# Block transposes on VectorE and plain copies in place of TensorE transposes for the feed-forward input

## The chip, the cores and the metric

One Trainium2 chip, all 8 cores. Each core holds one half of the 128-row slots of one of the four sequences. The metric is the device time of the slowest core, in microseconds (us).

## The reference

The shapes are x (4, 4096, 1024), weight (1024, 1024), 8 experts of rank 16. Cut to what is computed:

```python
xn = _layernorm(x)
out = _gelu(xn)
out_norm = out / max(norm(out), 1e-12)
ema_sim = einsum('btd,d->bt', out_norm, ema_norm)
sim_mat = einsum('btd,bsd->bts', out_norm, out_norm)
seq_sim = max over s < t of sim_mat        # row 0: ema_sim
familiarity = w_seq * seq_sim + (1.0 - w_seq) * ema_sim
gate = 1.0 - alpha + alpha * exp(-tau * familiarity)
x = x + out * gate[..., None]
z = _layernorm(x)
g = softmax(z @ gate_w.T)
t = einsum('nh,erh->ner', z, lora_U)
y = x + z @ weight.T + (1 / R) * einsum('ne,eor,ner->no', g, lora_V, t)
```

## The kernel before

A core works through 16 slots of 128 of its own rows (s = 0) and 128 of its partner's rows (s = 1). The normalised keys of both are transposed by TensorE into `ptr`, copied to `kT`, and each own slot is multiplied with all keys before it in steps of 512 columns (`similarity`); VectorE takes the maxima. The gate follows from them, then h, its layer norm z, and the feed-forward part of the slot: z is transposed by TensorE into the same bank `ptr`, copied to `z2T` (two buffers), and enters `lora_gate`, `base` and, after the softmax, `lora_out`. Every engine runs a fixed list of calls with semaphores between them; the list of TensorE interleaves the similarity steps of later slots with the feed-forward part of earlier ones. SyncE issues the loads of x and the stores of y in a list of its own.

Of the kernel before, what the change touches and what calls it, by code (L numbers as in the profile page):

```python
# [43 lines left out]
def build_program():  # L44
# [21 lines left out]
    kT = sb("kT", [128, NCHUNK, T], BF16)  # L66
# [7 lines left out]
    z2T = sb("z2T", [128, 2, NCHUNK, 128], BF16)  # L74
# [53 lines left out]
    lsg = sb("lsg", [128, 1], F32)  # L128
    lmg = sb("lmg", [128, 1], F32)
    lt = sb("lt", [128, 2], F32)  # L130
    lvx = sb("lvx", [128, 1], F32)
    lvg = sb("lvg", [128, 1], F32)
    lxg = sb("lxg", [128, 1], F32)
    lc = sb("lc", [128, 1], F32)
    lc2 = sb("lc2", [128, 1], F32)
    lq = sb("lq", [128, 1], F32)
# [236 lines left out]
    def pe_program(e):
# [114 lines left out]
        def base_half(o):  # L488
# [3 lines left out]
            for c in range(NCHUNK):  # L492
                e.matmul(psb[:, o, :], z2T[:, (NP - 1) % 2, c, :], wTb[:, c, 512 * o:512 * o + 512],  # L493
# [13 lines left out]
        similarity(4, 0, 1); lora_out(0); similarity(4, 1, 0); lora_gate(1); key_transposes(5, 0)
        similarity(4, 1, 1); base(1); key_transposes(5, 1); similarity(5, 0, 0); z_transposes(2)
        gated_transpose(1); similarity(5, 0, 1); lora_gate(2); lora_out(1); key_transposes(6, 0)
        similarity(5, 1, 0); similarity(5, 1, 1); key_transposes(6, 1); base(2); similarity(6, 0, 0)  # L510
        gated_transpose(2); similarity(6, 0, 1); lora_out(2); z_transposes(3); similarity(6, 1, 0)
        similarity(6, 1, 1); lora_gate(3); key_transposes(7, 0); base(3); key_transposes(7, 1)
        similarity(7, 0, 0); z_transposes(4); similarity(7, 0, 1); gated_transpose(3)
        key_transposes(8, 0); similarity(7, 1, 0); lora_gate(4); lora_out(3); key_transposes(8, 1)
        similarity(7, 1, 1); z_transposes(5); similarity(8, 0, 0); similarity(8, 0, 1)
        key_transposes(9, 0); similarity(8, 1, 0); similarity(8, 1, 1); key_transposes(9, 1)
        similarity(8, 2, 0); similarity(8, 2, 1); base(4); key_transposes(10, 0); similarity(9, 0, 0)
        gated_transpose(4); similarity(9, 0, 1); lora_gate(5); key_transposes(10, 1); lora_out(4)
        similarity(9, 1, 0); similarity(9, 1, 1); key_transposes(11, 0); similarity(9, 2, 0); base(5)
        key_transposes(11, 1); similarity(9, 2, 1); similarity(10, 0, 0); gated_transpose(5)  # L520
        z_transposes(6); similarity(10, 0, 1); lora_gate(6); similarity(10, 1, 0); lora_out(5)
        key_transposes(12, 0); similarity(10, 1, 1); similarity(10, 2, 0); key_transposes(12, 1)
        similarity(10, 2, 1); base(6); z_transposes(7); similarity(11, 0, 0); gated_transpose(6)
        z_transposes(8); similarity(11, 0, 1); lora_gate(7); lora_out(6); similarity(11, 1, 0)
        z_transposes(9); base(7); similarity(11, 1, 1); gated_transpose(7); similarity(11, 2, 0)
        lora_gate(8); lora_out(7); similarity(11, 2, 1); similarity(12, 0, 0); key_transposes(13, 0)
# [437 lines left out]
```

## Time and profile before

| what | before |
|---|---|
| time, median of 3 runs | 261.08 us (261.0 to 261.29) |
| time of the profiled execution | 260.52 us |
| its span on the slowest core | 259.0 us (255.5 to 259.0 over the cores) |
| TensorE busy | 222.9 us (86%) |
| VectorE busy | 194.6 us (75%) |
| ScalarE busy | 142.1 us (55%) |
| packets of the queue of SyncE | 7632, 27.2% of 16 engines' time |
| copies ptr to z2T, ScalarE x8 / VectorE x7 | 1012 ns / 681 ns (median) |
| three issues by SyncE with no wait between them begin at | 84.99, 85.42, 85.90 us |

The span is that of the slowest core in one profiled execution; busy times are sums over it, and the engines overlap. A chain of waits is read backwards from the last instruction: it names what each step was released by.

### The profile page before, as it was taken

How to read it: one execution, taken by the hardware profiler on the slowest of the kernel's cores; microseconds unless marked ns; L12 is line 12 of the kernel's file. 1: busy time of each engine (PE TensorE's matmuls, PEld its weight loads, DVE VectorE, ACT ScalarE, POOL GpSimd, SP SyncE). 2: the span in 40 equal slices, each digit the busy share in tenths (PEclk: the TensorE clock that was granted, in tenths of full speed). 3: DMA queues.
4: the chain of work that ended last, by engine and by line, in shares of the span. 5: the costliest groups of instructions: out<-in, count | busy, mean ns of one | idle time of the engine just before them, and what ended most of it. 6: DMA issues, size and time to landing. Idle time of an engine off the chain costs nothing.

```text
span 259.0 us, 5514 instructions; the slowest of 8 cores (255.5 to 259.0 us)
## 1 busy us (share of the span) xinstructions
PE 222.9 (86%) x1618; PEld 127.0 (49%) x1618; DVE 194.6 (75%) x454; ACT 142.1 (55%) x181; POOL 106.1 (41%) x205
## 2 busy tenths in 40 slices
PE   0002478799999999999999999999999999999993
PEld 0002365456575655555655555555564545544441
DVE  0487888999899989999999975967747554484742
ACT  2049898897799899794953529497130110001030
POOL 0396745555756545545273631434122402201400
PEclk9999997999999999999999999999999999999999
DMA  4799999400535712912602020202000101120033
GB/s 113 258 343 178 232 251 244 107 4 38 208 108 221 246 79 84 329 80 82 245 1 84 1 84 0 85 0 84 0 3 0 81 30 54 81 84 0 0 121 127
DMA packets 10174, 28.27 MB, mean 109 GB/s; under 512 B 2720, under 2 KB 2720, under 8 KB 10144
## 3 DMA queue, kind: packets, MB, share of 16 engines
q1 hardware_dynamic: 7632, 25.27, 27.2%
q0 software_dynamic: 2224, 2.64, 7.2%
q8 instruction: 14, 0.23, 0.3%
q14 instruction: 16, 0.13, 0.2%
q10 hardware_dynamic: 288, 0.01, 0.1%
HBM read 22.16 MB, written 8.39 MB: 118 GB/s over the span
## 4 chain that ended last, share of the span: by engine, by line
PE 81%; issue 6%; DMA 3%; DVE 3%; POOL 3%; ACT 1%; DVEq 1%; ACTq 0%; POOLq 0%
PE psq L417 45%; PE psb L459 19%; PE ptr L392 5%; DMA emacb<-emac 3%; PE psf L442 3%; PE ptr L399 2%; PE psb L473 2%; PE psb L493 1%; PE psq L459 1%; PE psq L426 1%; DVE kT L595 1%; DVE st L579 1%; DVE st L578 0%; POOL inv L270 0%; POOL ugb L246 0%
## 5 line engine op out<-in xcount | busy, mean ns | idle before, releaser
L417 PE MATMUL psq<-kT 128*128 128x512 bf16 (+3 forms) x640 | 133.4, 353 | 3.1 <-ACT kT L836 1.8
L417 PEld LDWEIGHTS psq<-kT 128*128 128x128 bf16 x640 | 60.4, 100 | 55.7 <-issue 4.9
L606 DVE TENSOR_REDUCE cmax<-psq 128x1 f32<-128x512 f32 (+3 forms) x80 | 48.2, 604 | 25.7 <-PE psq L417 17.4
L459 PE MATMUL psb<-wTb,z2T 128*128 128x512 bf16 x224 | 50.6, 379 | 0.0
L320 POOL TENSOR_TENSOR lexp<-cE,lsub 128x8 f32<-128x8 f32 x15 | 25.4, 1696 | 51.4 <-DVE lsub L667 51.2
L392 PE MATMUL ptr<-identb,ktok 128*128 128x128 bf16 x256 | 21.4, 232 | 16.9 <-DVE ktok L589 11.0
L459 PEld LDWEIGHTS psb<-wTb,z2T 128*128 128x128 bf16 x224 | 21.4, 98 | 23.5
L815 ACT ACTIVATE gm<-xm,nb,rs 128x1024 f32<-128x1024 f32 x15 | 18.5, 1236 | 22.8 <-DMA y<-gm 10.6
L392 PEld LDWEIGHTS ptr<-identb,ktok 128*128 128x128 bf16 x256 | 17.6, 104 | 21.5 <-issue 18.0
L855 ACT ACTIVATE tgTb<-psf 128x128 bf16<-128x128 f32 x16 | 4.4, 274 | 40.7 <-PE psf L464 40.7
L848 ACT ACTIVATE z2tok<-gm,hnb,hrs 128x1024 bf16<-128x1024 f32 x15 | 18.5, 1234 | 10.9 <-POOL hnb L313 10.9
L815 ACT ACTIVATE go<-xo,nb,rs 128x1024 f32<-128x1024 f32 x16 | 19.7, 1231 | 3.0 <-POOL nb L261 3.0
L421 PE MATMUL psm<-emaf,kT 128*128 128x1 bf16 x128 | 20.8, 173 | 0.0
L646 DVE SCALAR_TENSOR_TENSOR gm<-gm,gate,xm 128x1024 f32<-128x1024 f32 x15 | 19.2, 1279 | 1.0 <-DVE gate L639 0.9
L836 ACT COPY kT<-ptr 128x1024 bf16<-128x1024 bf16 x17 | 17.0, 1003 | 4.4 <-PE ptr L392 4.3
L695 DVE SCALAR_TENSOR_TENSOR gm<-psb,gm 128x1024 f32<-128x1024 f32 x14 | 17.1, 1220 | 1.0 <-PE psb L473 0.9
L823 ACT ACTIVATE junk<-go 128x1024 bf16<-128x1024 f32 x16 | 16.8, 1050 | 0.7
L823 ACT ACTIVATE junk<-gm 128x1024 bf16<-128x1024 f32 x16 | 16.8, 1050 | 0.7
L578 DVE BATCH_NORM_STATS2 st<-xm 128x6 f32<-128x512 f32 x16 | 10.8, 676 | 5.5 <-DMA xm<-x 5.5
L299 POOL TENSOR_TENSOR gx<-cE,gt 128x1 f32<-128x1 f32 x15 | 8.6, 576 | 14.4 <-DVE gt L634 14.4
L303 POOL TENSOR_TENSOR hve<-hmv,ceps 128x1 f32<-128x1 f32 x15 | 3.7, 249 | 24.0 <-DVE hmv L657 24.0
L830 ACT ACTIVATE ktok<-go,inv 128x1024 bf16<-128x1024 f32 x11 | 12.6, 1143 | 1.6 <-POOL inv L294 1.6
(119 smaller groups left out, 314.5 us busy)
## 6 DMA issues: line engine op xcount, KB each, us to landing
xm<-x SPq DMA_DIRECT2D x16, 512.0 KB, 7.5
xo<-x SPq DMA_DIRECT2D x16, 512.0 KB, 8.2
y<-gm SPq DMA_DIRECT2D x15, 512.0 KB, 2.7
wTb<-wt POOLq DMA_DIRECT2D x1, 2048.0 KB, 34.0
y<-gm SPq DMA_DIRECT2D x2, 256.0 KB, 2.1
ugb<-ug POOLq DMA_DIRECT2D x1, 272.0 KB, 13.0
vPb<-vp POOLq DMA_DIRECT2D x1, 256.0 KB, 34.5
identb<-ident SPq DMA_DIRECT2D x1, 32.0 KB, 9.6
```

Source lines behind the costliest of these rows:

```text
L320: e.tensor_tensor(lexp[:, m % 2, :], cE[:, :], lsub[:, m % 2, :], ALU.pow).then_inc(f_ex, 1)
L392: mm = e.transpose(ptr[:, c, :], ktok[:, 2 * (p % 2) + s, 128 * c:128 * c + 128], ident[:, :])
L417: mm = e.matmul(psq[:, n % 3, 0:w], kT[:, c, 128 * m:128 * m + 128], kT[:, c, 2048 * s + 512 * i:2048 * s + 512 * i + w], start=(c == 0), ...
L421: em = e.matmul(psm[:, 0:1], kT[:, c, 128 * m:128 * m + 128], emaf[:, c:c + 1], start=(c == 0), stop=(c == NCHUNK - 1), skip_group_check=True)
L459: e.matmul(ps[:, o, :], z2T[:, m % 2, c, :], wTb[:, c, 512 * o:512 * o + 512], start=(c == 0), stop=False, skip_group_check=True)
L606: e.reduce_max(cmax[:, m, 2 * i + s:2 * i + s + 1], psq[:, n % 3, 0:w], axis=AX.X).then_inc(q_red, 1)
L646: e.scalar_tensor_tensor(hm, hm, gate[:, m:m + 1], xm[:, m % NXM, :], ALU.mult, ALU.add).then_inc(h_up, 1)
L695: e.scalar_tensor_tensor(hm, base_bank(m), 1.0, hm, ALU.bypass, ALU.add).then_inc(f_add, 1)
L815: e.activation(gel(p, s), own(p)[s], AF.Gelu_apprx_tanh, bias=nb[:, p, s:s + 1], scale=rs[:, p, s:s + 1]).then_inc(k_gelu, 1)
L823: e.activation(junk[:, t % 2, :], gel(p, s), AF.Square, accum_out=ss[:, p, s:s + 1]).then_inc(k_sq, 1)
L836: e.copy(kT[:, :, col:col + 128], ptr[:, :, :]).then_inc(k_evac["A"], 1)
L848: e.activation(z2tok[:, m % 2, :], gm[:, m % NXM, :], AF.Identity, bias=hnb[:, m:m + 1], scale=hrs[:, m:m + 1]).then_inc(f_z, 1)
```

## The change

For slots 2 to 14 VectorE transposes z in 32x32 blocks, and SyncE issues 16 copies that put the blocks at their places in z2T. Slots 0, 1 and 15 stay on TensorE, and so do all keys (KB = 16, so that the code for keys by copies is not used). The layouts of z2T and of the partner's keys (now kTo) change, and the lists of calls of all engines are set anew, with another share of the normalisations and evacuations between VectorE and ScalarE. The diff, cut to its core:

```diff
+KB = 16
+ZB = 2
-NORM = "DDDDDAAAAAADDADAAAADAADDDADAAADA"
-EVAC = "DAADDADDDADAAADADAADAAADDDDAAADA"
-ZEVAC = "AAAAADADDDADADD"
+NORM = "DDDDDDAAAAAAAAAAAADAAADAAADAADAD"
+EVAC = "DADADADADADAADDAAADAAADAADDDDAAD"
+ZEVAC = "AA"
...
-    z2T = sb("z2T", [128, 2, NCHUNK, 128], BF16)
+    z2T = sb("z2T", [128, 2, 2, 128, 4], BF16)
+    zbl = sb("zbl", [128, 2, 2, 4, 128], BF16)
...
+    def z_chunk(m, c):
+        return z2T[:, m % 2, c // 4, :, c % 4]
...
     def z_in(m):
+        if m >= ZB:
+            return d_zb[m % 2], 256 * ((m - ZB) // 2 + 1)
         return f_zev[ZEVAC[m]], turn(ZEVAC, m)
...
+        def z_moves(m):
+            e.wait_ge(f_zb, m - ZB + 1)
+            if m >= 2:
+                e.wait_ge(f_out, m - 1)
+            for i in range(4):
+                for j in range(4):
+                    e.dma_start(z2T[32 * j:32 * j + 32, m % 2, :, 32 * i:32 * i + 32, :],
+                                zbl[32 * i:32 * i + 32, m % 2, :, j, :]).then_inc(d_zb[m % 2], 16)
...
+        z_moves(6); load_own(15); load_other(15); store(5); z_moves(7); z_moves(8); store(6); z_moves(9)
+        store(7); z_moves(10); store(8); z_moves(11); store(9); z_moves(12); store(10); z_moves(13)
+        store(11); z_moves(14); store(12); store(13); store(14); store_half(0); store_half(1)
...
-                              kT[:, c, 2048 * s + 512 * i:2048 * s + 512 * i + w], start=(c == 0),
+                keys = kTo[:, 16 * i:16 * i + w // 32, c, :] if s else kT[:, c, 512 * i:512 * i + w]
+                mm = e.matmul(psq[:, n % 3, 0:w], kT[:, c, 128 * m:128 * m + 128], keys, start=(c == 0),
...
-                    e.matmul(ps[:, o, :], z2T[:, m % 2, c, :], wTb[:, c, 512 * o:512 * o + 512],
+                    e.matmul(ps[:, o, :], z_chunk(m, c), wTb[:, c, 512 * o:512 * o + 512],
...
+        key_transposes(14, 0); similarity(12, 3, 0); lora_out(7); similarity(12, 3, 1)
+        key_transposes(14, 1); similarity(13, 0, 0); gated_transpose(8); base(8); lora_gate(9)
         similarity(13, 0, 1); similarity(13, 1, 0); similarity(13, 1, 1); similarity(13, 2, 0)
-        z_transposes(10); similarity(13, 2, 1); lora_gate(10); z_transposes(11); similarity(13, 3, 0)
-        similarity(13, 3, 1); similarity(14, 0, 0); base(9); gated_transpose(10); similarity(14, 0, 1)
-        lora_out(9); similarity(14, 1, 0); lora_gate(11); z_transposes(12); base(10)
-        similarity(14, 1, 1); gated_transpose(11); lora_out(10); similarity(14, 2, 0); lora_gate(12)
-        base(11); similarity(14, 2, 1); lora_out(11); gated_transpose(12); z_transposes(13)
-        similarity(14, 3, 0); base(12); lora_gate(13); lora_out(12); similarity(14, 3, 1)
-        similarity(15, 0, 0); similarity(15, 0, 1); gated_transpose(13); similarity(15, 1, 0)
-        similarity(15, 1, 1); similarity(15, 2, 0); similarity(15, 2, 1); similarity(15, 3, 0)
-        z_transposes(14); similarity(15, 3, 1); lora_gate(14); base(13); lora_out(13); base(14)
-        gated_transpose(14); z_half(0); z_half(1); lora_out(14); lora_gate(15); base_half(0)
+        similarity(13, 2, 1); lora_out(8); gated_transpose(9); similarity(13, 3, 0)
+        similarity(13, 3, 1); key_transposes(15, 0); base(9); key_transposes(15, 1); lora_gate(10)
+        lora_out(9); similarity(14, 0, 0); similarity(14, 0, 1); similarity(14, 1, 0)
+        similarity(14, 1, 1); base(10); gated_transpose(10); similarity(14, 2, 0); lora_gate(11)
+        similarity(14, 2, 1); similarity(14, 3, 0); similarity(14, 3, 1); lora_out(10)
+        gated_transpose(11); similarity(15, 0, 0); base(11); lora_gate(12); similarity(15, 0, 1)
+        similarity(15, 1, 0); lora_out(11); similarity(15, 1, 1); similarity(15, 2, 0)
+        gated_transpose(12); base(12); lora_gate(13); similarity(15, 2, 1); similarity(15, 3, 0)
+        similarity(15, 3, 1); gated_transpose(13); lora_out(12); base(13); lora_gate(14); base(14)
+        lora_out(13); z_half(0); z_half(1); gated_transpose(14); lora_out(14); lora_gate(15)
...
+        def z_blocks(m):
+            e.wait_ge(f_z, m + 1)
+            if m >= ZB + 2:
+                e.wait_ge(*z_in(m - 2))
+            for h in range(2):
+                mm = e.transpose(zbl[:, m % 2, h, :, :].rearrange("p j (t c) -> p j c t", c=4),
+                                 z2tok[:, m % 2, 512 * h:512 * h + 512].rearrange("p (c j r) -> p j c r", c=4, j=4))
+            mm.then_inc(f_zb, 1)
```

## Rows read from the trace of the kernel before

**Rows 1.** Windows: stretch, its length; busy us (x instructions) per engine; clock, DMA, GB/s.

```profile
80.00:120.00 40.00, 40.00 (x316) 23.09 (x315) 37.99 (x90) 35.23 (x44) 20.95 (x43) 1.00 0.40 145
120.00:160.00 40.00, 40.00 (x290) 22.43 (x287) 34.35 (x76) 21.84 (x28) 18.65 (x32) 1.00 0.22 80
...
200.00:240.00 40.00, 40.00 (x245) 20.43 (x244) 22.00 (x47) 4.60 (x7) 7.48 (x10) 1.00 0.13 53
```

**Rows 2.** Chain that ended last, 225 us on: start us, length us, engine, tile, line.

```profile
238.35 0.45 PE ptr L399 x8
238.79 1.73 PE psq L417 x8
...
241.05 3.45 PE psb L459 x16
```

**Rows 3.** Line 219, the two half stores at the end: issue in ns, landing.

```profile
L219 SPq DMA_DIRECT2D y<-gm x2: 332/332/332, 256.0 to 256.6; - x2
...
DMA to landing us min/median/max: 2.0/2.1/2.1
```

More of the change, by code:

```diff
@@ L65, in sem @@
         return ex.enter_context(nc.semaphore(name))
-    kT = sb("kT", [128, NCHUNK, T], BF16)
+    kT = sb("kT", [128, NCHUNK, T // 2], BF16)
+    kTo = sb("kTo", [128, T // 64, NCHUNK, 32], BF16)
     xm = sb("xm", [128, NXM, D], F32)
@@ L127, in build_program @@
     tgTb = sb("tgTb", [128, 2, 128], BF16)
[L128 to L136, printed above, removed]
+    lbuf = sb("lbuf", [128, 10], F32)
+    lt = lbuf[:, 0:2]
+    lsg = lbuf[:, 2:3]
+    lmg = lbuf[:, 3:4]
+    lvx = lbuf[:, 4:5]
+    lvg = lbuf[:, 5:6]
+    lxg = lbuf[:, 6:7]
+    lc = lbuf[:, 7:8]
+    lc2 = lbuf[:, 8:9]
+    lq = lbuf[:, 9:10]
     psq = ex.enter_context(nc.psum_tensor("psq", [128, 3, 512], F32))
@@ L159, in build_program @@
     k_tr, k_evac = sem("k_tr"), {"D": sem("k_evac_dve"), "A": sem("k_evac_act")}
+    k_bl, d_kb = sem("k_bl"), [sem(f"d_kb{i}") for i in range(2)]
     q_mm, q_ema, q_red, q_ecol, q_max = sem("q_mm"), sem("q_ema"), sem("q_red"), sem("q_ecol"), sem("q_max")
@@ L167, in build_program @@
     f_zev = {"D": sem("f_zev_dve"), "A": sem("f_zev_act")}
+    f_zb, d_zb = sem("f_zb"), [sem(f"d_zb{i}") for i in range(2)]
     f_nm, f_ls, f_ex, f_su = sem("f_nm"), sem("f_ls"), sem("f_ex"), sem("f_su")
@@ L188, in keys_in, with by_pe, ktok_free, ztok_free @@
     def keys_in(p, s):
+        if s == 1 and p >= KB:
+            return d_kb[p % 2], 256 * ((p - KB) // 2 + 1)
         return k_evac[EVAC[2 * p + s]], turn(EVAC, 2 * p + s)
+    def by_pe(p, s):
+        return 2 * p + s + 1 - max(0, p - KB + s)
+    def ktok_free(p, s):
+        return (k_bl, p - KB + 1) if s == 1 and p >= KB else (k_tr, by_pe(p, s))
+    def ztok_free(m):
+        return (f_zb, m - ZB + 1) if m >= ZB else (f_ztr, m + 1)
+    def z_chunk(m, c):
+        return z2T[:, m % 2, c // 4, :, c % 4]
     def z_in(m):
+        if m >= ZB:
+            return d_zb[m % 2], 256 * ((m - ZB) // 2 + 1)
         return f_zev[ZEVAC[m]], turn(ZEVAC, m)
+    def key_copy(p, s):
+        if s == 0:
+            return kT[:, :, 128 * p:128 * p + 128], ptr[:, :, :]
+        return (kTo[:, 4 * p:4 * p + 4, :, :].rearrange("p i c r -> p c i r"),
+                ptr[:, :, :].rearrange("p c (i r) -> p c i r", i=4))
+    def z_copy(m):
+        return (z2T[:, m % 2, :, :, :].rearrange("p h t c -> p h c t"),
+                ptr[:, :, :].rearrange("p (h c) t -> p h c t", h=2))
     def sp_program(e):
@@ L215, in store, with key_moves @@
             e.dma_start(yd[128 * m:128 * m + 128, :], gm[:, m % NXM, :]).then_inc(d_y[m % NXM], 16)
+        def key_moves(p):
+            e.wait_ge(k_bl, p - KB + 1)
+            for i in range(4):
+                for j in range(4):
+                    e.dma_start(kTo[32 * j:32 * j + 32, 4 * p + i, :, :],
+                                kbl[32 * i:32 * i + 32, p % 2, 256 * j:256 * j + 256]).then_inc(d_kb[p % 2], 16)
+        def z_moves(m):
+            e.wait_ge(f_zb, m - ZB + 1)
+            if m >= 2:
+                e.wait_ge(f_out, m - 1)
+            for i in range(4):
+                for j in range(4):
+                    e.dma_start(z2T[32 * j:32 * j + 32, m % 2, :, 32 * i:32 * i + 32, :],
+                                zbl[32 * i:32 * i + 32, m % 2, :, j, :]).then_inc(d_zb[m % 2], 16)
         def store_half(o):
@@ new lines, in pool_program @@
+        floor1(2, 1); rstd(4); inverse1(2, 1); shift(4); gate_exp(1); floor(3); inverse(3); h_var(0)
+        h_rstd(0); h_shift(0); var(5); rstd(5); shift(5); h_var(1); gate_exp(2); h_rstd(1); h_shift(1)
+        floor(4); inverse(4); softmax_exp(0); h_var(2); h_rstd(2); h_shift(2); var(6); gate_exp(3)
+        rstd(6); shift(6); floor(5); inverse(5); softmax_exp(1); var(7); gate_exp(4); floor(6); h_var(3)
+        rstd(7); inverse(6); h_rstd(3); shift(7); h_shift(3); var(8); softmax_exp(2); rstd(8); floor(7)
@@ new lines, in pool_program @@
+        gate_exp(5); h_var(4); inverse(7); h_rstd(4); shift(8); h_shift(4); var(9); rstd(9)
+        softmax_exp(3); floor(8); shift(9); inverse(8); gate_exp(6); var(10); rstd(10); shift(10)
+        floor(9); inverse(9); h_var(5); h_rstd(5); h_shift(5); gate_exp(7); softmax_exp(4); var(11)
+        floor(10); rstd(11); inverse(10); shift(11); var(12); h_var(6); rstd(12); h_rstd(6); gate_exp(8)
+        h_shift(6); shift(12); floor(11); inverse(11); softmax_exp(5); var(13); rstd(13); h_var(7)
+        shift(13); h_rstd(7); gate_exp(9); h_shift(7); floor(12); inverse(12); var(14); rstd(14)
@@ new lines, in pool_program @@
+        shift(14); softmax_exp(6); h_var(8); h_rstd(8); h_shift(8); h_var(9); h_rstd(9); h_shift(9)
+        var(15); rstd(15); floor(13); gate_exp(10); inverse(13); shift(15); h_var(10); h_rstd(10)
+        softmax_exp(7); h_shift(10); gate_exp(11); floor(14); inverse(14); h_var(11); h_rstd(11)
+        softmax_exp(8); h_shift(11); gate_exp(12); lines(); softmax_exp(9); floor(15); h_var(12)
+        inverse(15); h_rstd(12); h_shift(12); gate_exp(13); h_var(13); h_rstd(13); softmax_exp(10)
+        h_shift(13); softmax_exp(11); gate_exp(14); h_var(14); softmax_exp(12); h_rstd(14); h_shift(14)
@@ L373, in pe_program @@
+        softmax_exp(13); h_rstd(15); h_shift(15); softmax_exp(14)
     def pe_program(e):
@@ L441, in lora_gate @@
             for c in range(NCHUNK):
-                mm = e.matmul(psf[:, 0:136], z2T[:, m % 2, c, :], ugb[:, c, :], start=(c == 0),
+                mm = e.matmul(psf[:, 0:136], z_chunk(m, c), ugb[:, c, :], start=(c == 0),
                               stop=(c == NCHUNK - 1), skip_group_check=True)
@@ L492, in base_half @@
             for c in range(NCHUNK):
-                e.matmul(psb[:, o, :], z2T[:, (NP - 1) % 2, c, :], wTb[:, c, 512 * o:512 * o + 512],
+                e.matmul(psb[:, o, :], z_chunk(NP - 1, c), wTb[:, c, 512 * o:512 * o + 512],
                          start=(c == 0), stop=False, skip_group_check=True)
@@ L502, in pe_program @@
         similarity(0, 0, 1); key_transposes(1, 0); key_transposes(1, 1); similarity(1, 0, 0)
-        similarity(1, 0, 1); key_transposes(2, 0); key_transposes(2, 1); similarity(2, 0, 0)
+        similarity(1, 0, 1); key_transposes(2, 0); similarity(2, 0, 0); key_transposes(2, 1)
         similarity(2, 0, 1); key_transposes(3, 0); key_transposes(3, 1); similarity(3, 0, 0)
-        z_transposes(0); similarity(3, 0, 1); lora_gate(0); key_transposes(4, 0); base(0)
-        key_transposes(4, 1); similarity(4, 0, 0); gated_transpose(0); z_transposes(1)
@@ L507, in pe_program @@
[L507 to L524, printed above, removed]
@@ L525, in pe_program @@
-        z_transposes(9); base(7); similarity(11, 1, 1); gated_transpose(7); similarity(11, 2, 0)
-        lora_gate(8); lora_out(7); similarity(11, 2, 1); similarity(12, 0, 0); key_transposes(13, 0)
-        similarity(12, 0, 1); key_transposes(13, 1); base(8); gated_transpose(8); key_transposes(14, 0)
-        similarity(12, 1, 0); lora_gate(9); key_transposes(14, 1); lora_out(8); similarity(12, 1, 1)
-        similarity(12, 2, 0); similarity(12, 2, 1); gated_transpose(9); similarity(12, 3, 0)
@@ L542, in pe_program @@
-        base_half(1); gated_transpose(15); lora_half(0); lora_half(1)
+        z_transposes(0); similarity(3, 0, 1); lora_gate(0); base(0); key_transposes(4, 0)
+        key_transposes(4, 1); similarity(4, 0, 0); gated_transpose(0); similarity(4, 0, 1)
+        z_transposes(1); lora_out(0); similarity(4, 1, 0); similarity(4, 1, 1); lora_gate(1)
+        key_transposes(5, 0); base(1); key_transposes(5, 1); similarity(5, 0, 0); gated_transpose(1)
+        similarity(5, 0, 1); lora_out(1); similarity(5, 1, 0); key_transposes(6, 0); similarity(5, 1, 1)
@@ new lines, in pe_program @@
+        lora_gate(2); base(2); key_transposes(6, 1); similarity(6, 0, 0); similarity(6, 0, 1)
+        gated_transpose(2); similarity(6, 1, 0); key_transposes(7, 0); lora_gate(3); similarity(6, 1, 1)
+        key_transposes(7, 1); similarity(7, 0, 0); lora_out(2); similarity(7, 0, 1); similarity(7, 1, 0)
+        base(3); key_transposes(8, 0); gated_transpose(3); similarity(7, 1, 1); lora_out(3)
+        key_transposes(8, 1); similarity(8, 0, 0); similarity(8, 0, 1); lora_gate(4)
+        similarity(8, 1, 0); key_transposes(9, 0); similarity(8, 1, 1); base(4); key_transposes(9, 1)
@@ new lines, in pe_program @@
+        similarity(8, 2, 0); similarity(8, 2, 1); similarity(9, 0, 0); key_transposes(10, 0)
+        similarity(9, 0, 1); gated_transpose(4); similarity(9, 1, 0); key_transposes(10, 1); lora_out(4)
+        similarity(9, 1, 1); lora_gate(5); similarity(9, 2, 0); base(5); key_transposes(11, 0)
+        similarity(9, 2, 1); similarity(10, 0, 0); key_transposes(11, 1); similarity(10, 0, 1)
+        gated_transpose(5); similarity(10, 1, 0); lora_gate(6); lora_out(5); similarity(10, 1, 1)
+        similarity(10, 2, 0); key_transposes(12, 0); base(6); key_transposes(12, 1)
@@ new lines, in pe_program @@
+        similarity(10, 2, 1); similarity(11, 0, 0); similarity(11, 0, 1); similarity(11, 1, 0)
+        gated_transpose(6); similarity(11, 1, 1); lora_gate(7); similarity(11, 2, 0)
+        key_transposes(13, 0); lora_out(6); similarity(11, 2, 1); key_transposes(13, 1)
+        similarity(12, 0, 0); similarity(12, 0, 1); base(7); similarity(12, 1, 0); gated_transpose(7)
+        similarity(12, 1, 1); lora_gate(8); similarity(12, 2, 0); similarity(12, 2, 1)
+        key_transposes(14, 0); similarity(12, 3, 0); lora_out(7); similarity(12, 3, 1)
@@ L545, in dve_program @@
+        base_half(0); base_half(1); gated_transpose(15); lora_half(0); lora_half(1)
     def dve_program(e):
@@ L600, in z_evac, with key_blocks @@
                 e.wait_ge(f_out, m - 1)
-            e.tensor_copy(z2T[:, m % 2, :, :], ptr[:, :, :]).then_inc(f_zev["D"], 1)
+            e.tensor_copy(*z_copy(m)).then_inc(f_zev["D"], 1)
+        def key_blocks(p):
+            e.wait_ge(*normed(p, 1))
+            if p >= KB + 2:
+                e.wait_ge(*keys_in(p - 2, 1))
+            e.transpose(kbl[:, p % 2, :].rearrange("p (j c t) -> p j c t", j=4, c=NCHUNK),
+                        ktok[:, 2 * (p % 2) + 1, :].rearrange("p (c j r) -> p j c r", c=NCHUNK, j=4)
+                        ).then_inc(k_bl, 1)
+        def z_blocks(m):
[6 more added lines that the diff above has]
+            mm.then_inc(f_zb, 1)
         def step_max(m, i, s):
@@ L728, in z_half_evac @@
             e.wait_ge(f_out, NP - 2)
-            e.tensor_copy(z2T[:, (NP - 1) % 2, 4:8, :], pzt[1]).then_inc(t_ed, 1)
+            e.tensor_copy(z2T[:, (NP - 1) % 2, 1, :, :].rearrange("p t c -> p c t"), pzt[1]).then_inc(t_ed, 1)
         def residual_half(o):
@@ new lines, in dve_program @@
+        moments(2, 1); stats(3, 0); normalise(0, 1); moments(3, 0); stats(3, 1); normalise(1, 0)
+        moments(3, 1); stats(4, 0); normalise(1, 1); moments(4, 0); step_max(0, 0, 1); key_evac(1, 0)
+        first_max(); stats(4, 1); normalise(2, 0); moments(4, 1); gate_power(0); step_max(1, 0, 0)
+        ema_column(1); step_max(1, 0, 1); key_evac(2, 0); gate_mix(0); slot_max(1); h_add(0)
+        normalise(2, 1); gate_power(1); stats(5, 0); gate_mix(1); h_stats(0); moments(5, 0); h_add(1)
+        ema_column(2); h_moments(0); step_max(2, 0, 0); stats(5, 1); key_evac(3, 0); moments(5, 1)
@@ new lines, in dve_program @@
+        step_max(2, 0, 1); h_stats(1); slot_max(2); h_moments(1); gate_power(2); step_max(3, 0, 0)
+        gate_mix(2); stats(6, 0); h_add(2); moments(6, 0); logit_max(0); h_stats(2); logit_sub(0)
+        step_max(3, 0, 1); ema_column(3); h_moments(2); slot_max(3); stats(6, 1); key_evac(4, 0)
+        moments(6, 1); gate_power(3); exp_sum(0); exp_rec(0); gated(0); gate_mix(3); h_add(3)
+        step_max(4, 0, 0); h_stats(3); stats(7, 0); step_max(4, 0, 1); moments(7, 0); residual(0)
+        logit_max(1); step_max(4, 1, 0); ema_column(4); logit_sub(1); step_max(4, 1, 1); key_evac(5, 0)
@@ new lines, in dve_program @@
+        stats(7, 1); slot_max(4); z_blocks(2); moments(7, 1); gate_power(4); exp_sum(1); h_moments(3)
+        exp_rec(1); gated(1); gate_mix(4); h_add(4); step_max(5, 0, 0); h_stats(4); stats(8, 0)
+        residual(1); moments(8, 0); step_max(5, 0, 1); stats(8, 1); logit_max(2); step_max(5, 1, 0)
+        moments(8, 1); logit_sub(2); ema_column(5); step_max(5, 1, 1); z_blocks(3); slot_max(5)
+        key_evac(6, 1); gate_power(5); exp_sum(2); h_moments(4); exp_rec(2); gated(2); step_max(6, 0, 0)
@@ new lines, in dve_program @@
+        moments(11, 0); residual(3); step_max(8, 0, 0); h_moments(5); slot_max(7); h_stats(6)
+        normalise(9, 0); gate_power(7); step_max(8, 0, 1); logit_max(4); stats(11, 1); gate_mix(7)
+        logit_sub(4); moments(11, 1); key_evac(9, 0); ema_column(8); step_max(8, 1, 0); stats(12, 0)
+        step_max(8, 1, 1); moments(12, 0); exp_sum(4); h_add(7); exp_rec(4); z_blocks(5)
+        step_max(8, 2, 0); h_stats(7); step_max(8, 2, 1); gated(4); step_max(9, 0, 0); stats(12, 1)
+        step_max(9, 0, 1); moments(12, 1); h_moments(6); slot_max(8); stats(13, 0); gate_power(8)
@@ new lines, in dve_program @@
+        step_max(9, 1, 0); moments(13, 0); residual(4); gate_mix(8); step_max(9, 1, 1); logit_max(5)
+        ema_column(9); h_add(8); normalise(11, 0); logit_sub(5); step_max(9, 2, 0); h_stats(8)
+        z_blocks(6); key_evac(11, 0); exp_sum(5); step_max(9, 2, 1); exp_rec(5); stats(13, 1)
+        step_max(10, 0, 0); moments(13, 1); gated(5); slot_max(9); h_moments(7); stats(14, 0)
+        gate_power(9); step_max(10, 0, 1); moments(14, 0); stats(14, 1); gate_mix(9); step_max(10, 1, 0)
+        moments(14, 1); residual(5); step_max(10, 1, 1); ema_column(10); logit_max(6); h_add(9)
@@ new lines, in dve_program @@
+        logit_sub(6); step_max(10, 2, 0); h_stats(9); z_blocks(7); exp_sum(6); h_moments(8)
+        stats(15, 0); key_evac(12, 1); moments(15, 0); step_max(10, 2, 1); exp_rec(6); h_moments(9)
+        stats(15, 1); step_max(11, 0, 0); moments(15, 1); gated(6); slot_max(10); step_max(11, 0, 1)
+        gate_power(10); z_blocks(8); step_max(11, 1, 0); gate_mix(10); ema_column(11); z_blocks(9)
+        normalise(13, 0); step_max(11, 1, 1); h_add(10); step_max(11, 2, 0); key_evac(13, 0)
+        residual(6); h_stats(10); key_evac(13, 1); step_max(11, 2, 1); logit_max(7); h_moments(10)
@@ new lines, in dve_program @@
+        step_max(12, 0, 0); logit_sub(7); slot_max(11); step_max(12, 0, 1); gate_power(11); exp_sum(7)
+        exp_rec(7); gated(7); gate_mix(11); h_add(11); z_blocks(10); h_stats(11); ema_column(12)
+        step_max(12, 1, 0); logit_max(8); h_moments(11); step_max(12, 1, 1); logit_sub(8)
+        normalise(14, 1); step_max(12, 2, 0); step_max(12, 2, 1); key_evac(14, 0); exp_sum(8)
+        residual(7); step_max(12, 3, 0); exp_rec(8); step_max(12, 3, 1); gated(8); slot_max(12)
+        gate_power(12); step_max(13, 0, 0); gate_mix(12); h_add(12); z_blocks(11); h_stats(12); cross()
@@ new lines, in dve_program @@
+        step_max(13, 0, 1); logit_max(9); h_moments(12); logit_sub(9); step_max(13, 1, 0)
+        ema_column(13); step_max(13, 1, 1); step_max(13, 2, 0); exp_sum(9); exp_rec(9); gated(9)
+        step_max(13, 2, 1); residual(8); normalise(15, 1); step_max(13, 3, 0); step_max(13, 3, 1)
+        slot_max(13); gate_power(13); gate_mix(13); z_blocks(12); h_add(13); residual(9); h_stats(13)
+        key_evac(15, 1); step_max(14, 0, 0); logit_max(10); h_moments(13); step_max(14, 0, 1)
+        logit_sub(10); step_max(14, 1, 0); ema_column(14); step_max(14, 1, 1); exp_sum(10); exp_rec(10)
@@ new lines, in dve_program @@
+        gated(10); z_blocks(13); step_max(14, 2, 0); logit_max(11); logit_sub(11); step_max(14, 2, 1)
+        exp_sum(11); step_max(14, 3, 0); exp_rec(11); gated(11); step_max(14, 3, 1); residual(10)
+        slot_max(14); gate_power(14); step_max(15, 0, 0); gate_mix(14); h_add(14); h_stats(14)
+        logit_max(12); h_moments(14); logit_sub(12); step_max(15, 0, 1); exp_sum(12); exp_rec(12)
+        step_max(15, 1, 0); residual(11); gated(12); ema_column(15); step_max(15, 1, 1); z_blocks(14)
@@ L804, in act_program @@
+        step_max(15, 2, 0); logit_max(13); logit_sub(13); step_max(15, 2, 1); exp_sum(13); exp_rec(13)
+        step_max(15, 3, 0); gated(13); step_max(15, 3, 1); residual(12); slot_max(15); gate_power(15)
+        gate_mix(15); mean_line(); var_line(); h_half(0); h_half(1); var_sum(); logit_max(14)
+        logit_sub(14); exp_sum(14); exp_rec(14); gated(14); residual(13); z_half_evac(); residual(14)
+        logit_max(15); exp_rec(15); gated(15); residual_half(0); residual_half(1)
     def act_program(e):
@@ L833, in key_evac @@
         def key_evac(p, s):
-            col = 2048 * s + 128 * p
-            e.wait_ge(k_tr, 2 * p + s + 1)
-            e.copy(kT[:, :, col:col + 128], ptr[:, :, :]).then_inc(k_evac["A"], 1)
+            e.wait_ge(k_tr, by_pe(p, s))
+            e.copy(*key_copy(p, s)).then_inc(k_evac["A"], 1)
         def z_evac(m):
@@ L841, in z_evac @@
                 e.wait_ge(f_out, m - 1)
-            e.copy(z2T[:, m % 2, :, :], ptr[:, :, :]).then_inc(f_zev["A"], 1)
+            e.copy(*z_copy(m)).then_inc(f_zev["A"], 1)
         def z_tokens(m):
@@ L873, in z_half_evac @@
             e.wait_ge(f_out, NP - 2)
-            e.copy(z2T[:, (NP - 1) % 2, 0:4, :], pzt[0]).then_inc(t_ea, 1)
+            e.copy(z2T[:, (NP - 1) % 2, 0, :, :].rearrange("p t c -> p c t"), pzt[0]).then_inc(t_ea, 1)
         def softmax_exp():
@@ new lines, in act_program @@
+        key_evac(4, 1); gated_evac(0); square(5, 1); gelu(6, 0); z_evac(1); normalise(5, 0)
+        square(6, 0); normalise(5, 1); gelu(6, 1); square(6, 1); key_evac(5, 1); gated_evac(1)
+        normalise(6, 0); gelu(7, 0); normalise(6, 1); key_evac(6, 0); square(7, 0); z_tokens(3)
+        gelu(7, 1); square(7, 1); normalise(7, 0); gated_evac(2); gelu(8, 0); normalise(7, 1)
+        z_tokens(4); square(8, 0); key_evac(7, 1); gelu(8, 1); square(8, 1); gelu(9, 0); normalise(8, 0)
+        square(9, 0); normalise(8, 1); gated_evac(3); key_evac(8, 0); gelu(9, 1); key_evac(8, 1)
@@ new lines, in act_program @@
+        square(9, 1); gelu(10, 0); square(10, 0); normalise(9, 1); z_tokens(5); gelu(10, 1)
+        square(10, 1); normalise(10, 0); key_evac(9, 1); normalise(10, 1); gelu(11, 0); key_evac(10, 0)
+        square(11, 0); gated_evac(4); gelu(11, 1); key_evac(10, 1); square(11, 1); z_tokens(6)
+        normalise(11, 1); gelu(12, 0); square(12, 0); key_evac(11, 1); gelu(12, 1); gated_evac(5)
+        square(12, 1); z_tokens(7); normalise(12, 0); normalise(12, 1); key_evac(12, 0); gelu(13, 0)
+        square(13, 0); gelu(13, 1); z_tokens(8); square(13, 1); z_tokens(9); gated_evac(6)
@@ new lines, in act_program @@
+        normalise(13, 1); gelu(14, 0); square(14, 0); z_tokens(10); gelu(14, 1); gated_evac(7)
+        square(14, 1); normalise(14, 0); z_tokens(11); key_evac(14, 1); gated_evac(8); gelu(15, 0)
+        square(15, 0); gelu(15, 1); square(15, 1); normalise(15, 0); gated_evac(9); z_tokens(12)
+        exp_table(); key_evac(15, 0); z_tokens(13); gated_evac(10); gated_evac(11); z_tokens(14)
+        gated_evac(12); gated_evac(13); gate_exp(); z_half(0); z_half(1); z_half_evac(); gated_evac(14)
+        softmax_exp(); gated_evac(15)
```

151 lines of the change are left out of this document (27 added, 124 removed).

## Prediction

> From 80 us on TensorE has no free time: it is busy in all of the 40 us stretches up to 240 us [rows 1]. What leaves its stream there shortens the kernel, what makes it wait lengthens it.
>
> The change removes eight transposes in each of 13 slots. One slot's set holds TensorE 0.45 us [rows 2], so at most 13 x 0.45 = 5.9 us go, if all else stays hidden. VectorE pays two block transposes a slot and gives up seven evacuations; TensorE waits for it only now and then, so I count nothing for that.
>
> What is added is the way of z from VectorE to z2T: 16 copies, issued one after another by SyncE. An issue takes 0.33 us and a 256 KB store lands 2.1 us after it [rows 3]; back to back in the busy middle the issues came 0.43 to 0.48 us apart. Sixteen make 6.9 us, and with the landing about 9 us, against 0.45 us and an evacuation of 0.7 to 1.0 us before. The moves of slot m may start only after lora_out(m-2), because z2T has two buffers. In the new order TensorE has this work between lora_out(m-2) and lora_gate(m), with 1.73 us for a 512-column similarity and 3.45 us for a base [rows 2]: for slot 14 one base, 3.5 us; for slot 12 a similarity and a base, 5.2 us; for slot 13 two and a base, 7 us; for 9 and 10 about 7.5 to 8 us; for the others over 10. The waits are then about 5.5, 3.8, 2 and 1.3 plus 1, some 13 us in all, none of them covered by other TensorE work, as its order is fixed. Sum: 261.1 - 5.9 + 13 = 268; as some copies should issue faster, I take 267 us.
>
> The strongest way to the other side: an 8 KB copy has a quarter of a load's rows, and if it issues in 0.2 us a slot needs about 5 us, only slot 14 waits some 1.5 us, and the time is 257 us.
>
> I predict 267 us, 255 to 276; faster by over 0.2% 0.29, within 0.2% 0.03, slower 0.68.

## The result and the profile after

The kernel after takes 365.13 us (median of 4 runs, 364.23 to 366.5) against 261.04 us before (260.96 to 261.29): ratio 1.399, 95% interval 1.3935 to 1.4044. The forecast was 267 us, 255 to 276.

| what | before | after |
|---|---|---|
| time of the profiled execution | 260.52 us | 364.23 us |
| its span on the slowest core | 259.0 us | 362.6 us |
| TensorE busy | 222.9 us | 246.9 us |
| TensorE not busy (span less busy) | 36.1 us | 115.7 us |
| VectorE busy | 194.6 us | 216.0 us |
| packets of the queue of SyncE | 7632 | 24272 |

The span grew by 103.6 us: 79.6 us in which TensorE does nothing, and 24.0 us in which it is busy for longer, though it has 104 transposes less.

The windows of the kernel after, in the columns of [rows 1]:

```profile
80.00:120.00 40.00, 25.73 (x145) 13.81 (x146) 20.00 (x49) 16.23 (x20) 9.76 (x19) 0.79 0.37 115
120.00:160.00 40.00, 28.22 (x191) 15.31 (x189) 27.49 (x59) 23.20 (x29) 12.05 (x27) 0.91 0.26 79
...
200.00:240.00 40.00, 30.73 (x182) 16.41 (x183) 25.65 (x49) 9.62 (x12) 7.42 (x12) 0.87 0.09 25
```

TensorE was busy in all of each of these stretches before; now it stands idle for 9 to 14 of 40 us, and its granted clock is 0.79 to 0.91 in place of 1.00. VectorE, the busiest of the others, has 20.00 us of work in the first of them where it had 37.99: the wait is not for an engine that is overloaded. The waits of TensorE in the kernel after name it (who waited for whom, us in total, times, the longest):

```profile
PE psf L497 <- DMA z2T<-zbl: 68.7, 11, 9.7
...
PE psf L497 <- ACT tgTb L923: 5.9, 1, 5.9
```

Line 497 is `lora_gate`: in 11 of the 13 slots it waits for the copies into z2T. The instructions on z2T and zbl in the kernel after (ns min/median/max, first and last start, us from issue to landing) answer to [rows 3]:

```profile
L268 SPq DMA_DIRECT2D z2T<-zbl x208: 585/597/1663, 71.0 to 341.6; - x104
L668 DVE STREAM_TRANSPOSE zbl<-z2tok x26: 1278/1334/1361, 68.4 to 315.7; 128x512 bf16<-128x512 bf16 x26
...
DMA to landing us min/median/max: 1.8/1.8/3.2
```

An issue takes 0.60 us where the half stores take 0.33 us. The queue of SyncE in order of time (start, length) shows what 16 of them come to:

```profile
292.81 10.18 SPq L268 DMA_DIRECT2D z2T<-zbl  x16
303.09 0.52 SPq L252 DMA_DIRECT2D y<-gm  x1
312.18 10.17 SPq L268 DMA_DIRECT2D z2T<-zbl  x16
322.45 0.52 SPq L252 DMA_DIRECT2D y<-gm  x1
332.06 10.17 SPq L268 DMA_DIRECT2D z2T<-zbl  x16
```

These sets of 16 last 10.2 us, 0.64 us from issue to issue (others in this kernel up to 11.4 us); with 1.8 us of landing that is 12.0 us for a move. From its first issue to the lora_gate that waits for it the trace shows 11.7 us (304.52 - 292.81 and 323.88 - 312.18). TensorE over the first two of these moves, slots 12 and 13 (start, length, and in brackets the idle time before):

```profile
292.13 0.59 PE L528 MATMUL psb<-vPb,tgTb 128*128 128x512 bf16 x2
...
304.52 1.07 PE L497 MATMUL psf<-ugb,z2T 128*128 128x136 bf16 x8 [6.14 <-DMA z2T<-zbl]
305.39 3.62 PE L473 MATMUL psq<-kTo,kT 128*128 128x512 bf16 x8
...
311.50 0.59 PE L528 MATMUL psb<-vPb,tgTb 128*128 128x512 bf16 x2
311.93 1.89 PE L473 MATMUL psq<-kTo,kT 128*128 128x512 bf16 x8
...
323.88 0.93 PE L497 MATMUL psf<-ugb,z2T 128*128 128x136 bf16 x8 [4.82 <-DMA z2T<-zbl]
```

lora_out(10) (line 528) ends at 292.7, the move of slot 12 starts at 292.81, lora_gate(12) at 304.52. Only then does the stream of TensorE come to lora_out(11), at 311.50, and only that lets the move of slot 13 start, at 312.18. Here each move hangs on what TensorE does behind its wait for the one before. The eight matmuls of a similarity step take 3.62 us right after the wait and 1.89 us some microseconds later. The granted clock in windows of the kernel after:

```profile
298.40:304.50 6.10, 0.00 (x0) 0.01 (x1) 0.35 (x1) 0.00 (x0) 0.00 (x0) 0.93 0.19 51
305.40:308.80 3.40, 3.40 (x10) 1.21 (x9) 0.54 (x3) 0.00 (x0) 2.35 (x3) 0.50 0.03 5
...
311.90:315.40 3.50, 3.50 (x18) 1.58 (x17) 3.50 (x6) 0.00 (x0) 0.00 (x0) 1.00 0.08 16
```

After 6.1 idle us the clock is at 0.50, the lower of its two levels (1.2 GHz), and comes back to 1.00 (2.4 GHz). The eight matmuls of lora_gate take 0.93 to 1.07 us behind 10 of the 11 waits, and 0.64 us in slot 11, where there is no wait, and in slot 7, behind the shortest wait (4.05 us). So most waits are paid once as idle time and again in slow matmuls, and the 24.0 us of longer busy time fit that: in the kernel with four copies a slot, below, the waits and the longer busy time go together.

The other lora_gates that wait for a move (slots 2 to 7, then 9, 10 and 14):

```profile
83.98 1.07 PE L497 MATMUL psf<-ugb,z2T 128*128 128x136 bf16 x8 [6.73 <-DMA z2T<-zbl]
...
106.70 1.07 PE L497 MATMUL psf<-ugb,z2T 128*128 128x136 bf16 x8 [9.72 <-DMA z2T<-zbl]
...
134.97 1.07 PE L497 MATMUL psf<-ugb,z2T 128*128 128x136 bf16 x8 [7.11 <-DMA z2T<-zbl]
...
160.96 1.07 PE L497 MATMUL psf<-ugb,z2T 128*128 128x136 bf16 x8 [5.62 <-DMA z2T<-zbl]
...
180.61 1.06 PE L497 MATMUL psf<-ugb,z2T 128*128 128x136 bf16 x8 [6.12 <-DMA z2T<-zbl]
...
203.38 0.64 PE L497 MATMUL psf<-ugb,z2T 128*128 128x136 bf16 x8 [4.05 <-DMA z2T<-zbl]
...
246.72 1.07 PE L497 MATMUL psf<-ugb,z2T 128*128 128x136 bf16 x8 [5.62 <-DMA z2T<-zbl]
...
271.78 1.07 PE L497 MATMUL psf<-ugb,z2T 128*128 128x136 bf16 x8 [6.15 <-DMA z2T<-zbl]
...
343.80 1.07 PE L497 MATMUL psf<-ugb,z2T 128*128 128x136 bf16 x8 [6.62 <-DMA z2T<-zbl]
```

In slots 2 to 7 the start of a move hangs on something else than lora_out. The block transposes of slots 2, 3 and 4 in the kernel after, from VectorE's timeline (start, length, and in brackets the idle time before), with the step before those of slot 3 for which VectorE waits:

```profile
68.42 2.48 DVE L668 STREAM_TRANSPOSE zbl<-z2tok 128x512 bf16<-128x512 bf16 x2
...
87.54 0.69 DVE L631 BATCH_NORM_STATS2 st<-xo 128x6 f32<-128x512 f32 x1 [9.15 <-DMA xo<-x]
...
89.80 2.46 DVE L668 STREAM_TRANSPOSE zbl<-z2tok 128x512 bf16<-128x512 bf16 x2
...
120.52 2.43 DVE L668 STREAM_TRANSPOSE zbl<-z2tok 128x512 bf16<-128x512 bf16 x2
```

and the moves of slots 2 and 4, from SyncE's, with the load that stands behind the first:

```profile
71.04 11.40 SPq L268 DMA_DIRECT2D z2T<-zbl  x16
82.53 0.53 SPq L241 DMA_DIRECT2D xo<-x  x1
...
123.09 10.19 SPq L268 DMA_DIRECT2D z2T<-zbl  x16
```

These moves start 0.14 us after the blocks are there (68.42 + 2.48 = 70.90; 120.52 + 2.43 = 122.95), 8.5 and 9.0 us after the buffer came free, and TensorE reaches lora_gate before the copies land. It is so in slots 3, 5, 6 and 7 too: every one of these moves starts 0.13 or 0.14 us after its blocks.

The blocks themselves come late, 9 to 21 us after ScalarE has finished z of the slot, because VectorE's list has other steps before them, and some of these wait for the move before. The load of `xo` issued at 82.53 us stands behind the move of slot 2 in SyncE's list, though its buffer came free at 45.6 us; VectorE, which needs it before the blocks of slot 3, is idle for 9.15 us. For slot 4 it is the load behind the move of slot 3, 9.49 us. Before the blocks of slots 5 to 7 VectorE stands idle for 5.8, 5.7 and 7.0 us until TensorE has got through lora_gate of the slot before, which waits for that slot's move. VectorE's waits for these loads with 16 copies a slot (us in total, times, the longest):

```profile
DVE st L631 <- DMA xo<-x: 20.9, 3, 9.5
```

and with four:

```profile
DVE st L630 <- DMA xo<-x: 4.1, 3, 1.7
```

The chain that ended last puts it together (shares of the span by engine, then by line):

```profile
PE 33%; SPq 31%; issue 11%; DVE 9%; DMA 9%; ACT 4%; POOL 1%; DVEq 1%; ACTq 0%; POOLq 0%
SPq L268 31%; PE psq L473 19%; DMA z2T<-zbl 6%; PE psf L497 4%; PE psb L514 3%; DVE zbl L668 3%; PE ptr L447 2%; DMA emacb<-emac 2%; PE psb L528 2%; PE psq L514 1%; DVE st L631 1%; PE psb L548 1%; DMA y<-gm 1%; DVE st L632 1%; DVE hst L722 1%
```

The 208 issues take 31% of the chain, 112 us of 362.6; TensorE has 33%, where it had 81% before.

### The profile page after: what moved, and what is told of

Its sections match the earlier page's. It is cut to its first block, busy times and chain, and to the rows that moved or that the text cites. A ratio compares the mean times of both kernels' runs of the same rounds, so it can differ in the third digit from the quotient of the medians.

```text
span 362.6 us, 5525 instructions; the slowest of 8 cores (355.8 to 362.6 us)
## 1 busy us (share of the span) xinstructions
PE 246.9 (68%) x1514; PEld 135.5 (37%) x1514; DVE 216.0 (60%) x470; ACT 144.0 (40%) x178; POOL 97.9 (27%) x205
## 3 DMA queue, kind: packets, MB, share of 16 engines
q1 hardware_dynamic: 24272, 28.69, 24.9%
## 4 chain that ended last, share of the span: by engine, by line
PE 33%; SPq 31%; issue 11%; DVE 9%; DMA 9%; ACT 4%; POOL 1%; DVEq 1%; ACTq 0%; POOLq 0%
SPq L268 31%; PE psq L473 19%; DMA z2T<-zbl 6%; PE psf L497 4%; PE psb L514 3%; DVE zbl L668 3%; PE ptr L447 2%; DMA emacb<-emac 2%; PE psb L528 2%; PE psq L514 1%; DVE st L631 1%; PE psb L548 1%; DMA y<-gm 1%; DVE st L632 1%; DVE hst L722 1%
## 5 line engine op out<-in xcount | busy, mean ns | idle before, releaser
L473 PE MATMUL psq<-kT 128*128 128x512 bf16 (+3 forms) x320 | 79.7, 386 | 2.4 <-DVE kT L647 2.4
L473 PE MATMUL psq<-kTo,kT 128*128 128x512 bf16 (+3 forms) x320 | 74.0, 380 | 3.7 <-ACT kTo L904 3.1
L497 PE MATMUL psf<-ugb,z2T 128*128 128x136 bf16 x128 | 14.8, 284 | 77.4 <-DMA z2T<-zbl 68.7
L668 DVE STREAM_TRANSPOSE zbl<-z2tok 128x512 bf16<-128x512 bf16 x26 | 32.1, 1332 | 27.1 <-DMA z2T<-zbl 19.4
L473 PEld LDWEIGHTS psq<-kT 128*128 128x128 bf16 x320 | 33.4, 109 | 36.3 <-issue 14.6
L473 PEld LDWEIGHTS psq<-kTo,kT 128*128 128x128 bf16 x320 | 31.8, 107 | 35.3 <-issue 13.7
L497 PEld LDWEIGHTS psf<-ugb,z2T 128*128 128x128 bf16 x128 | 11.5, 131 | 82.9 <-issue 82.7
L514 PEld LDWEIGHTS psb<-wTb,z2T 128*128 128x128 bf16 x224 | 25.2, 115 | 24.9 <-issue 4.5
L764 DVE SCALAR_TENSOR_TENSOR gm<-psb,gm 128x1024 f32<-128x1024 f32 x14 | 16.9, 1206 | 11.7 <-PE psb L528 11.6
L631 DVE BATCH_NORM_STATS2 st<-xo 128x6 f32<-128x512 f32 x16 | 10.8, 673 | 20.9 <-DMA xo<-x 20.9
L899 ACT ACTIVATE ktok<-gm,inv 128x1024 bf16<-128x1024 f32 x10 | 11.5, 1146 | 29.3 <-POOL inv L349 29.3
```

The source lines that it names most:

```text
L497: mm = e.matmul(psf[:, 0:136], z_chunk(m, c), ugb[:, c, :], start=(c == 0), stop=(c == NCHUNK - 1), skip_group_check=True)
L514: e.matmul(ps[:, o, :], z_chunk(m, c), wTb[:, c, 512 * o:512 * o + 512], start=(c == 0), stop=False, skip_group_check=True)
L668: mm = e.transpose(zbl[:, m % 2, h, :, :].rearrange("p j (t c) -> p j c t", c=4), z2tok[:, m % 2, 512 * h:512 * h + 512].rearrange("p (c j ...
L764: e.scalar_tensor_tensor(hm, base_bank(m), 1.0, hm, ALU.bypass, ALU.add).then_inc(f_add, 1)
```

## The experiments

Four kernels ran beside the kernel before, which took 261.23 us (median) on that chip. Theory: the number of issues that SyncE makes one after another sets the time. Rivals: the 1024 small pieces a slot; the new lists, layouts and block transposes; the two buffers of z2T.

### Four copies a slot in place of 16

```diff
-            return d_zb[m % 2], 256 * ((m - ZB) // 2 + 1)
+            return d_zb[m % 2], 64 * ((m - ZB) // 2 + 1)
...
             for i in range(4):
-                for j in range(4):
-                    e.dma_start(z2T[32 * j:32 * j + 32, m % 2, :, 32 * i:32 * i + 32, :],
-                                zbl[32 * i:32 * i + 32, m % 2, :, j, :]).then_inc(d_zb[m % 2], 16)
+                e.dma_start(z2T[:, m % 2, :, 32 * i:32 * i + 32, :],
+                            zbl[:, m % 2, :, i, :]).then_inc(d_zb[m % 2], 16)
```

> Each slot's z is moved by 4 copies of 128 partitions in place of 16 copies of 32: the same bytes, the same 256-byte pieces (1024 a slot), a quarter of the issues. Left out: the blocks stay in their quarter of the partitions, so z2T holds the wrong blocks. Theory (the number of issues by SyncE, 0.64 us each one after another, sets the time): a move falls from 10.2 + 1.8 = 12 us to 2.6 + 1.8 = 4.4 us, TensorE's wait for z2T falls from 68.7 to under 15 us, and the time to 258 to 280 us. Rival (the 1024 small pieces a slot): landing stays as long as now or longer, the time stays above 350 us. Rival (new lists, layouts, block transposes on VectorE): it stays above 330 us.

Measured: 270.85 us, ratio to before 1.0361 (1.0274 to 1.0449). The copies in this kernel (ns, then us to landing):

```profile
L267 SPq DMA_DIRECT2D z2T<-zbl x52: 594/606/922, 72.5 to 249.3; - x52
...
DMA to landing us min/median/max: 2.0/2.0/3.6
```

One move in the timeline of SyncE:

```profile
183.56 2.55 SPq L267 DMA_DIRECT2D z2T<-zbl  x4
```

The whole of TensorE's waits for z2T in this kernel:

```profile
PE psf L496 <- DMA z2T<-zbl: 1.6, 1, 1.6
```

The same bytes in the same pieces now take 2.6 + 2.0 us, TensorE's wait falls from 68.7 to 1.6 us, its busy time from 246.9 to 221.1 us, and 94.3 us of the 104 are gone. An issue of a copy with four times the pieces still takes 0.61 us. That 94.3 us over 156 issues less comes to 0.60 us for each, the length of one issue, is partly chance: 25.8 of the 94.3 us are busy time of TensorE, and in two of the 13 slots nothing waited for the copies. The rivals "pieces" and "lists, layouts, block transposes" are out as main cause.

### One copy a slot

```diff
-            return d_zb[m % 2], 256 * ((m - ZB) // 2 + 1)
+            return d_zb[m % 2], 16 * ((m - ZB) // 2 + 1)
...
-            for i in range(4):
-                for j in range(4):
-                    e.dma_start(z2T[32 * j:32 * j + 32, m % 2, :, 32 * i:32 * i + 32, :],
-                                zbl[32 * i:32 * i + 32, m % 2, :, j, :]).then_inc(d_zb[m % 2], 16)
+            e.dma_start(z2T[:, m % 2, :, :, :].rearrange("p h t c -> p (h t c)"),
+                        zbl[:, m % 2, :, :, :].rearrange("p h j x -> p (h j x)")).then_inc(d_zb[m % 2], 16)
```

> Each slot's z is moved by one copy of 128 partitions, 2 KB in one piece per partition. Left out: no block goes to another place, so z2T holds zbl as it is. Theory (number of issues): a move takes 0.6 + 1.8 = 2.4 us; the time is 2 to 10 us under that with four copies, 255 to 270 us. Rival (small pieces): this run alone is fast, and the one with four copies stays above 350 us. Rival (lists, layouts, block transposes): above 330 us, as with four copies.

Measured: 268.33 us, ratio 1.0265 (1.0173 to 1.0357). 39 issues less than with four copies bring 2.5 us, on two runs each whose ratios to before overlap in their intervals: at four the move is already all but off the path. With one copy TensorE has no wait for the copies into z2T any more, so what is left, 7.1 us over the kernel before, is not such a wait.

### The new lists, with TensorE transposing z

```diff
-ZB = 2
+ZB = NP
-ZEVAC = "AA"
+ZEVAC = "AA" + "D" * 13
...
-        gated_transpose(11); similarity(15, 0, 0); base(11); lora_gate(12); similarity(15, 0, 1)
+        gated_transpose(11); z_transposes(12); similarity(15, 0, 0); base(11); lora_gate(12);
...
-        slot_max(13); gate_power(13); gate_mix(13); z_blocks(12); h_add(13); residual(9); h_stats(13)
...
+        step_max(14, 3, 1); residual(10); slot_max(14); gate_power(14); z_evac(12); step_max(15, 0, 0);
...
-        store(7); z_moves(10); store(8); z_moves(11); store(9); z_moves(12); store(10); z_moves(13)
+        store(7); store(8); store(9); store(10);
```

Shown for slot 12, and done so for slots 2 to 14.

> The lists of all engines and the layouts of the changed kernel, but z of slots 2 to 14 is transposed by TensorE as before: each set of transposes stands one or two similarity steps ahead of its lora_gate, VectorE copies it to z2T, there are no block transposes and no copies. Theory (number of issues): TensorE does not wait for a move, the time is 258 to 275 us. Rival (lists and layouts): it stays above 330 us, with the same low granted clock.

Measured: 303.47 us, ratio 1.1609 (1.1511 to 1.1708): neither theory's figure. The evacuations into the new layout of z2T in this kernel (ns):

```profile
L656 DVE COPY z2T<-ptr x13: 2403/2433/2479, 80.6 to 279.4; 128x1024 bf16<-128x1024 bf16 x13
```

and TensorE's wait for them:

```profile
PE psf L497 <- DVE z2T L656: 14.4, 7, 3.4
```

The same copy took 681 ns in the layout of before. The run takes the change's block transposes off VectorE (32.1 us) and puts about as much there in evacuations (13 x 2.4 = 31.7 us); its TensorE has these waits and 104 transposes more, which the change does not have, so the run says nothing clear on the lists. These waits are a part of its 42 us; where the rest comes from stays open. The runs with four copies and with one, which keep the lists, show that these don't make the 104 us.

### Three buffers for z2T and zbl, 16 copies a slot

```diff
-    z2T = sb("z2T", [128, 2, 2, 128, 4], BF16)
+    z2T = sb("z2T", [128, 3, 2, 128, 4], BF16)
...
-    zbl = sb("zbl", [128, 2, 2, 4, 128], BF16)
+    zbl = sb("zbl", [128, 3, 2, 4, 128], BF16)
...
-            if m >= 2:
-                e.wait_ge(f_out, m - 1)
+            if m >= 3:
+                e.wait_ge(f_out, m - 2)
...
-            if m >= ZB + 2:
-                e.wait_ge(*z_in(m - 2))
+            if m >= ZB + 3:
+                e.wait_ge(*z_in(m - 3))
```

> 16 copies a slot as in the change, but z2T and zbl have three buffers, so that a move waits for lora_out of three slots earlier. Theory (issues themselves, and lists in which the next move hangs on what TensorE does behind its wait for this one): SyncE still spends 10.2 us a slot, the late starts become rarer, the time is 315 to 355 us. Rival (the moves are long but hidden if they may start one slot earlier: two buffers are the cause): it falls below 285 us.

Measured: 315.15 us, ratio 1.2056 (1.1902 to 1.2211), at the lower end of what the theory gave and far from the rival's 285. Two of the lora_gates of this kernel on TensorE, slots 7 and 9:

```profile
201.23 0.64 PE L497 MATMUL psf<-ugb,z2T 128*128 128x136 bf16 x8 [3.88 <-DMA z2T<-zbl]
...
232.54 0.64 PE L497 MATMUL psf<-ugb,z2T 128*128 128x136 bf16 x8
```

and TensorE's waits for z2T:

```profile
PE psf L497 <- DMA z2T<-zbl: 36.3, 6, 7.5
```

Slots 2 to 7 wait much as with two buffers, 36.3 us in all; slots 9 to 14 do not wait any more. So there are two kinds of late start: lora_out of two slots earlier, which the third buffer cures, and late block transposes on VectorE, which it leaves as they are. The third buffers of z2T and zbl together are worth 50 us (the run does not part them). Two buffers alone cost little: with four copies and two buffers the kernel takes 270.85 us.

## Why the prediction was wrong

**The main cause.** Sixteen copies a slot are issued one after another by SyncE at 0.64 us each; with 1.8 us of landing z reaches TensorE about 12 us after its copies may start, and TensorE, whose order is fixed, waits 68.7 us for it in 11 of the 13 slots. With four copies a slot, of the same bytes in the same 256-byte pieces, the kernel took 270.85 us in place of 365.13, and the wait fell to 1.6 us.

**The direction** was right and for the right reason: issues by SyncE, in series, against a TensorE that had no free time. The time, 267 us forecast and 365.13 measured, failed on the terms of the sum.

**The issue.** It was priced at 0.43 us, from three large stores and loads in the kernel before that began 0.43 and 0.48 us apart. The third of these took 0.73 us itself and the next began 0.83 us after it, which the price left out. The copies between places on the chip took 0.60 us and came 0.64 us apart. The 16 issues and the landing took 12.0 us, not 9. "As some copies should issue faster" and the other side of 0.2 us for a copy of 8 KB and a quarter of the rows had no row behind them: a copy is 16 KB, an issue of 32 partitions took 0.60 us, and one of 128 partitions in the same pieces 0.61 us.

**The slots that wait.** This is the step that failed. The prediction let the copies of slot m (its move) start with lora_out(m-2) alone, the step that frees the buffer, and counted the work of TensorE from there to lora_gate(m), the first step that reads the buffer; to VectorE, which makes the blocks, it gave no cost. For slots 9, 10, 12, 13 and 14 this was the right account: it gave 13.6 us of waits, with 3 us more for each longer move 28.6 us, and the trace has 5.62 + 6.15 + 6.14 + 4.82 + 6.62 = 29.35 us. That the sums meet so closely is partly luck: slot 14 waits 1.9 us less than this, slot 10 about 2 us more. "For the others over 10" us, and so no wait, was wrong: slots 2 to 7 wait 6.73 + 9.72 + 7.11 + 5.62 + 6.12 + 4.05 = 39.35 us. (Slots 8 and 11 did not wait for their copies.) The block transposes of slots 2 and 4 end at 70.90 and 122.95 us, and their moves start 0.14 us later, with the buffer long free. With a third buffer and all 16 copies the kernel took 315.15 us: slots 9 to 14 waited no more, slots 2 to 7 still waited 36.3 us. The move has two conditions, the buffer and the blocks, and the prediction read only the first. The blocks stand in VectorE's list behind steps that wait, directly or through a load in SyncE's list, for the move before: VectorE was idle for 9.15 us ahead of the blocks of slot 3, until a load came that SyncE had issued only after the move of slot 2. So a long move also made the next one start late.

**What a wait costs.** The prediction charged idle time alone. After an idle stretch of 6.1 us TensorE's granted clock was 0.50, its lower level of 1.2 GHz, and eight matmuls of a similarity step took 3.62 us; some microseconds later, at 1.00 (2.4 GHz), 1.89 us. TensorE's busy time rose from 222.9 to 246.9 us with 104 transposes less, and was 221.1 us with four copies a slot. So of the 103.6 us of longer span 68.7 are waits for the copies into z2T, 24.0 longer busy time, and 10.9 other idle time.

**What else queues behind the moves.** The prediction kept SyncE's other work out. Besides the loads there are the stores. The moves of slots 7 and 8 hold SyncE's list from 191.6 to 218.6 us. The rows that the store behind them takes are ready at 210.2 us, it is issued at 218.71, and ScalarE, which needs the buffer, stands still for 22.2 us up to 221.98; 8.5 us of it are this queue.

**The gain.** 5.9 us for transposes taken off TensorE did not come even with the moves out of the way: with one copy a slot the kernel took 268.33 us, 7.1 us more than before. VectorE's 26 block transposes take 32.1 us where the seven evacuations took 7 x 0.68 = 4.8 us, and VectorE was busy in all of the stretch from 120 to 160 us of that run (34.35 of 40 us before). Of TensorE's waits in that run 34 us name VectorE, against 27 us before. That the block transposes are what holds the last 7 us is argued from this, not shown by a run: no run parts them from the new lists and the new shares of VectorE and ScalarE. The prediction counted nothing for it. The Trainium skill, "VectorE: DVE Perf Modes", section "The three transpose paths", gives 311 ns for the blocks of a 128x128 tile; the trace comes near that, with 1334 ns for four such tiles in one instruction, 334 ns each.

## What to carry to other kernels

Price a transfer that is cut into many copies by the issues of one queue in series, not by its bytes: 16 x 0.64 us here, and copies of four times the bytes issued in the same time each. For each wait on it list every condition of its start, the producer's place in its own list as well as the buffer's release, and see how far ahead of the consumer the last one falls. Look also at what stands behind the issues in their queue: a load held up there can delay the very engine that prepares the next transfer. And where TensorE was full, a new wait cost more here than its length, since the matmuls behind it ran at half the clock.

## What the runs showed of the hardware

The length of an issue by SyncE did not follow the bytes of the copy: 0.33 us for a 256 KB store of 128 partitions, 0.60 us for 16 KB in 256-byte pieces of 32 partitions, 0.61 us for 64 KB in such pieces of 128 partitions, 0.47 us for 256 KB in pieces of 2 KB between places on the chip. It was also longer right behind the copies: in the kernel after, the first load or store behind each set of 16 took 0.52 or 0.53 us, most others from 64 us on 0.34 to 0.39 us.

Writing z2T with neighbouring elements 8 bytes apart made an evacuation of 128x1024 slower on both engines: 2.43 us on VectorE (0.68 before), 2.45 us on ScalarE (1.01 before). The weight loads of `base` that read it at this distance took 113 ns (with four copies a slot, at a granted clock near that of before) in place of 98.
